# Gated cross-attention block: attention scores from three 128-column products per pair instead of two 256-column ones

## The edit

The four pairs now accumulate hi·hi, hi·lo and lo·hi in one bank, `s_sum`, by `mm3`, with 128 columns in each product; lo·lo is no longer computed. VectorE scales that sum and adds the bias in one pass over each half of the rows; `score_b` and its semaphore are gone. The memory layout of the two banks is reordered so that the four pairs share the first; the adapter products still use both.

```diff
-        s_two = ctx.enter_context(nc.psum_tensor("s_two", [P, PB, 2, P], F32))
+        s_two = ctx.enter_context(nc.psum_tensor("s_two", [P, 2, PB, P], F32))
...
+        s_sum = s_two[:, 0, :, :]
+        s_half = [s_two[:, i, :, :].rearrange("p b c -> p (b c)") for i in range(2)]
...
                 for p in range(PB):
-                    mm = both(pe, s_two[:, p, :, :], parts(qt, slice(None), cols(p, P)), kt[:, p, :, :])
+                    mm = mm3(pe, s_sum[:, p, :], parts(qt, slice(None), cols(p, P)), [kt[:, p, part, :] for part in range(2)], True, True)
                 mm.then_inc(s_ps, 1)
...
-                for part, to, plus, done in ((1, score_b, bias_m[s % 2], score_b_done),
-                                             (0, score, score_b, score_done)):
-                    for b in range(2):
-                        rows = cols(b, S)
-                        last = dve.scalar_tensor_tensor(out=to[rows, :, :], in0=s_two[rows, :, part, rows],
-                                                        scalar=SCALE, in1=plus[rows, :, :],
-                                                        op0=ALU.mult, op1=ALU.add)
-                    last.then_inc(done, 1)
-                    dve.wait_ge(done, n + 1)
+                for b in range(2):
+                    rows = cols(b, S)
+                    last = dve.scalar_tensor_tensor(out=score[rows, :, :], in0=s_sum[rows, :, rows], scalar=SCALE,
+                                                    in1=bias_m[s % 2][rows, :, :], op0=ALU.mult, op1=ALU.add)
+                last.then_inc(score_done, 1)
+                dve.wait_ge(score_done, n + 1)
                 dve.tensor_reduce(row_max[:, :], score[:, :, :], X, ALU.max).then_inc(max_done, 1)
```

More of the change, by code:

```diff
@@ L87, in flamingo_block @@
         shifted = sb("shifted", [P, PB, S])
-        score_b = sb("score_b", [P, PB, S])
         attn = sb("attn", [P, BLK])
@@ L131, in flamingo_block @@
         vo_bank = [pb(f"vo_bank{i}") for i in range(2)]
-        s_two = ctx.enter_context(nc.psum_tensor("s_two", [P, PB, 2, P], F32))
+        s_two = ctx.enter_context(nc.psum_tensor("s_two", [P, 2, PB, P], F32))
         pv_two = ctx.enter_context(nc.psum_tensor("pv_two", [P, PB, 2, P], F32))
-        s_half, pv_half = ([two[:, 2 * i:2 * i + 2, :, :].rearrange("p a b c -> p (a b c)") for i in range(2)]
-                           for two in (s_two, pv_two))
+        s_sum = s_two[:, 0, :, :]
+        s_half = [s_two[:, i, :, :].rearrange("p b c -> p (b c)") for i in range(2)]
+        pv_half = [pv_two[:, 2 * i:2 * i + 2, :, :].rearrange("p a b c -> p (a b c)") for i in range(2)]
         t_bank = pv_half[0]
@@ L160, in flamingo_block @@
         gate_done, exp_done, var_done = sem("gate_done"), sem("exp_done"), sem("var_done")
-        score_b_done, score_done, max_done, shift_done, sum_done, inv_done, rscale_done, prob_done = (
-            sem(f"{m}_done") for m in ("score_b", "score", "max", "shift", "sum", "inv", "rscale", "prob"))
+        score_done, max_done, shift_done, sum_done, inv_done, rscale_done, prob_done = (
+            sem(f"{m}_done") for m in ("score", "max", "shift", "sum", "inv", "rscale", "prob"))
         ot_sum, acc_done, stats_done, aggr_done, rstd_done, xn_done, u_done, y_done = (
```

## The computation

```python
q = (layernorm(x) @ Wq).reshape(b, lq, h, dh)
k = (ctx @ Wk).reshape(b, lk, h, dh)
v = (ctx @ Wv).reshape(b, lk, h, dh)
score = einsum('bqhd,bkhd->bhqk', q, k) / sqrt(dh) + position_bias
score = where(mask, score, -inf)
probs = where(mask, softmax(score), 0)
x = x + tanh(g_xattn) * (einsum('bhqk,bkhd->bqhd', probs, v) @ Wo)
x = x + tanh(g_ffn) * lora_dense(layernorm(x))
```

## Where the time went without the edit

| | |
|---|---|
| time, median of 3 runs (lowest, highest) | 1895.37 us (1894.49, 1895.81) |
| span of the profiled execution | 1893.1 us |
| TensorE matmul busy (PE) | 1826.3 us, 96% |
| TensorE weight load busy (PEld) | 1615.6 us, 85% |
| VectorE busy (DVE) | 1174.6 us, 62% |
| ScalarE busy (ACT) | 659.6 us, 35% |
| GpSimd busy (POOL) | 790.2 us, 42% |
| mean granted TensorE clock | 0.986 of full speed |

### One profiled run, no edit

How to read it: one execution, slowest core, us unless ns; L and a number is a source line. 1 busy time by engine, 2 the same in 40 slices (tenths; PEclk the granted TensorE clock), 3 DMA queues, 4 the chain that set the end, 5 groups by cost and what they waited for, 6 DMA issues and landing times.

```text
span 1893.1 us, 30362 instructions
## 1 busy us (share of the span) xinstructions
PE 1826.3 (96%) x10656; PEld 1615.6 (85%) x10656; DVE 1174.6 (62%) x2178; ACT 659.6 (35%) x1216; POOL 790.2 (42%) x872
## 2 busy tenths in 40 slices
PE   4899999999999999999879999999999999999988
PEld 4788888888888888888669888888888888888876
DVE  4866666666666666666756666666666666666674
ACT  3333333333333333333223333333333333333331
POOL 2343434444444444444324434344444444444423
PEclk9999999999999999999889999999999999999999
DMA  4211111111111111101231011111111011111001
GB/s 156 79 56 50 44 55 55 50 36 41 55 50 54 46 55 50 48 30 56 67 111 69 29 50 55 50 44 55 55 50 42 36 55 50 55 44 55 17 1 45
DMA packets 37343, 99.60 MB, mean 53 GB/s; under 512 B 5136, under 2 KB 5392, under 8 KB 37312
## 3 DMA queue, kind: packets, MB, share of 16 engines
q1 hardware_dynamic: 35136, 96.09, 15.1%
q10 hardware_dynamic: 2176, 3.10, 0.5%
HBM read 94.98 MB, written 4.19 MB: 52 GB/s over the span
## 4 chain that ended last, share of the span: by engine, by line
PE 94%; DVE 4%; ACT 1%; issue 1%; ACTq 1%; POOL 0%; DVEq 0%; POOLq 0%
PE vo_bank L174 13%; PE vo_bank L176 13%; PE vo_bank L175 13%; PE q_bank L174 7%; PE q_bank L175 7%; PE q_bank L176 7%; PE k_bank L174 6%; PE k_bank L176 6%; PE k_bank L175 6%; PE s_two L196 3%; PE s_two L197 3%; PE pv_two L196 3%; PE pv_two L197 3%; PE pv_two L323 3%; ACTq L533 1%
## 5 line engine op out<-in xcount | busy, mean ns | idle before, releaser
L886 POOL TENSOR_TENSOR shifted<-score,row_max 128x256 f32<-128x256 f32 x128 | 78.5, 613 | 795.7 <-DVE row_max L650 795.7
L174 PE MATMUL vo_bank<-wv_hi,ct_hi 128*128 128x256 f32 x1024 | 295.4, 289 | 18.9 <-POOL wv_lo L841 18.9
L176 PE MATMUL vo_bank<-wv_hi,ct_lo 128*128 128x256 f32 x1024 | 290.7, 284 | 0.0
L175 PE MATMUL vo_bank<-wv_lo,ct_hi 128*128 128x256 f32 x1024 | 290.5, 284 | 0.0
L629 DVE TENSOR_TENSOR acc<-vo_bank,acc 128x512 f32<-128x512 f32 x256 | 176.9, 692 | 93.6 <-PE vo_bank L176 90.4
L174 PEld LDWEIGHTS vo_bank<-wv_hi,ct_hi 128*128 128x128 f32 x1024 | 197.0, 192 | 21.3 <-issue 18.9
L841 POOL TENSOR_TENSOR ot_lo<-attn,ot_hi 128x512 fp32r<-128x512 f32 x128 | 165.3, 1291 | 118.4 <-ACT ot_hi L438 118.4
L174 PE MATMUL vo_bank<-wo_hi,ot_hi 128*128 128x512 f32 x512 | 207.2, 405 | 7.2 <-DVE acc L629 5.5
L174 PE MATMUL q_bank<-xt_hi,wq_hi 128*128 128x512 f32 x512 | 203.0, 396 | 2.8 <-DVE xt_lo L600 2.8
L175 PE MATMUL q_bank<-xt_lo,wq_hi 128*128 128x512 f32 x512 | 202.0, 394 | 0.0
L176 PE MATMUL vo_bank<-wo_hi,ot_lo 128*128 128x512 f32 x512 | 201.6, 394 | 0.0
(11 more groups left out here) (128 smaller groups left out, 4011.3 us busy)
## 6 DMA issues: line engine op xcount, KB each, us to landing
raw_q<-in_wq SPq DMA_DIRECT2D x31, 512.0 KB, 3.3
raw_k<-in_wk SPq DMA_DIRECT2D x31, 512.0 KB, 4.9
raw_v<-in_wv SPq DMA_DIRECT2D x31, 512.0 KB, 5.7
raw_bias<-in_pair_bias SPq DMA_DIRECT2D x62, 256.0 KB, 2.6
raw_o<-in_wo SPq DMA_DIRECT2D x31, 512.0 KB, 3.2
stage<-in_ctxt SPq DMA_DIRECT2D x16, 256.0 KB, 4.4
acc<-in_x SPq DMA_DIRECT2D x16, 256.0 KB, 4.2
out<-y_out SPq DMA_DIRECT2D x16, 256.0 KB, 2.0
```

Source lines behind the costliest of these rows:

```text
L174: pe.matmul(to, left[0], right[0], start=first, stop=False)
L175: pe.matmul(to, left[0], right[1], start=False, stop=False)
L176: return pe.matmul(to, left[1], right[0], start=False, stop=last)
L886: pool.tensor_tensor(shifted[:, :, :], score[:, :, :], row_max[:, :].unsqueeze(2).to_broadcast([P, PB, S]), ALU.subtract).then_inc(shift_d ...
```

## On the chip

The kernel now needs 2.3% more time.

The kernel became slower: 1938.58 us (median; 1937.49 to 1939.85) against 1895.47 us before in the same comparison, a ratio of 1.023 with a 95% interval of 1.0218 to 1.0243, or 43.1 us.

The account below looks back on a forecast made before the run. TensorE was taken to bound the kernel: from 1895 us, twelve score products at 1.80 us a slot more, 230 us in all, with VectorE's saving about 0, gave a forecast of 2122 us, range 1900 to 2150 us.

Parts of the forecast that it names:

- the side: Whole kernel: slower by over 0.2%, chance 0.81.
- TensorE's burst reaches the end almost in full: Score products on TensorE: whatever twelve take more or less than eight reaches the kernel's end almost in full, 128 times.
- the price of one product: Each short score product on TensorE: likeliest 0.23 us, as long as a 512-column product; twelve take 2.76 us a slot.
- four passes: Score products on TensorE: 128 columns taken through the array four times, the estimate behind 0.23 us each.
- the better figure: Score products on TensorE priced like 128-column transposes, 0.11 us each: 0.36 us a slot more, 46 us in all.
- VectorE's pass is worth nothing: VectorE in each slot: two of four passes at 0.42 us removed, off the chain, worth about 0.
- The way to the other side: Score products at the 256-column per-column rate, 0.06 us each, 0.72 us a slot: 1864 us; chance of faster 0.12.

## Review

### Why the prediction was right on the side and wrong on the size

**The main cause.** The loss comes from the number of products, not from their columns: with two products of 128 columns per pair instead of three, 512 fewer in all, the kernel took 1882.2 us instead of 1938.6 us, 0.110 us for each. Each product brings a stationary operand of 128 columns, and its width sets the distance to the next product. In the changed kernel 128-column products start 0.11 us apart; with the stationary operand cut to 64 columns they start 0.06 us apart and the kernel took 1863.4 us; with the moving operand cut to 64 columns instead they stayed at 0.11 us and the kernel took 1938.7 us, as the change itself did. So twelve products of 128 columns cost 1.35 us where eight of 256 cost 0.96 us, and 128 slots of 0.39 us make 50 us. VectorE's shorter pass gives back 5.6 us; the sum, 44 us, answers to the 43.1 us measured. The reading is that the next product waits for the load of its stationary operand, which a short stream doesn't cover. It rests on the weight loads' starts, which stand at the same distance, on the recorded loads, which last 0.19 us with 128 columns and 0.14 us with 64, and on the dependence on the stationary width; no run separated the load from another cost of a wide stationary operand.

The Trainium skill, TensorE: Matmul & The Clock Gate, section LDWEIGHTS (loading the stationary operand), gives a load's time in ns as about its columns over 1.2, an estimate of 107 ns for 128 columns. This case's trace agrees: 0.11 us between starts with 128 stationary columns. The Trainium skill, TensorE: Matmul & The Clock Gate, section Back-to-back issue gap, says that load and product together set the spacing of a stream of such pairs. The trace agrees, as the spacing followed the load's width here. The same section of the Trainium skill puts that spacing at about 81 ns for 128 moving columns. Here it is 0.11 us, and the measurement decides.

**Right: TensorE's burst reaches the end almost in full.** The argument was that TensorE hardly waits for another engine from slot to slot, so that the products' extra time counts 128 times. Two slots went from 26.87 to 27.63 us, the 0.38 us per slot that the burst itself shows.

**Wrong: the price of one product.** The step that failed is the likeliest price of a short product of these operands, which the prediction set to that of a 512-column one, 0.23 us, as if 128 columns went through the array in four passes: 230 us in all and 2122 us (the sum from its own terms is 2125 us). Measured, the twelve take 0.112 us each, 50 us in all. Of four passes nothing is seen: with a 64-column stationary operand, products that stream 128 columns start 0.06 us apart, half of the 0.12 us of 256. The same prediction had named the better figure: four transposes of 128 columns at 0.11 us each, 46 us in all. That was a row of this kernel with 128 columns; the 0.23 us was the row of a 512-column product, and no row spoke for the four passes. Even the 46 us come so near to 43.1 us partly by luck, as the products cost 50 us and VectorE gave 5.6 us back. The size of the move was put at more than five times what came; the side was right, for another reason than the one held likeliest, and the range, 1900 to 2150 us, held the time only because it was wide.

**Wrong: VectorE's pass is worth nothing.** The chain of before had 4% of VectorE in it, and the prediction took all of the pass as lying outside. With the shorter pass alone the kernel took 1888.9 us against 1894.6 us. The loop's period didn't change. But where the loop starts and runs out, the chain goes through VectorE's passes over the scores: in the first two slots, in the last slot of the first half of the tokens, in the first of the second half, and in the last of all. With the shorter pass TensorE's score products came 1.6 us earlier from the third slot on and 4.3 us earlier in the second half, and the span ended 5.1 us earlier.

**The way to the other side** assumed 0.06 us for each product, 1864 us. With the stationary operand cut to 64 columns the starts do stand 0.06 us apart, but not with 128. That this run took 1863.4 us, almost the same figure, is luck in part: its twelve products cost 0.77 us a slot and not 0.72 us, as the first product behind them waits longer, and VectorE's 5.6 us make up for it.

### What to carry to other kernels

Where each product brings a stationary operand of its own, count products, not columns: with 128 stationary columns a product of these four-byte operands cost 0.11 us whether it streamed 64 or 128 columns, and 0.12 us with 256, so a third product per pair cost more than the columns saved. Two of the three products of a pair bring the same q hi, and the trace shows a load for each, 0.11 us like one of a new operand; whether one load could serve both, no run tested. A row of the same kernel with the same width, here the transposes, was a better price than a theory about how the array might take the data. A small share of an engine in the chain is worth locating: of VectorE's 4%, some stood at the ends of each half, where its passes do count.

### What the runs showed of the hardware that was not expected

With 128 columns on the stationary side, streaming 64, 128 and 256 columns cost nearly the same: 0.11, 0.11 and 0.12 us between starts. The first product of a burst behind long ones is the exception: its successor starts after 0.06 us with 128 columns streamed and after 0.03 us with 64 (1804.75 to 1804.78), and the first long product behind the burst is held longer, 0.17 us in place of 0.12 with 128 columns and 0.20 us (1806.01 to 1806.21) with 64. With 64 stationary columns the first gap is like the others, 0.06 us, and the first long product, with 128 stationary columns, is still held for 0.17 us. So a burst's first gap is no measure of its price; its whole length up to the second product behind it is.
